# Attention front and chunk loop: other PSUM banks for the V projection, fewer vector operations in the state update, and a residual add moved to GpSimd

## What was changed

Three parts, in the attention alone. First, the V projection takes the four banks 2 to 5 (`p_py` and `p_fr`) in place of banks 0 to 3 (`p_pp` and `p_py`), and its record of evictions is shared with the Q and K projections: a bank of theirs now waits for the last reader of that bank, where before it waited for everything emitted on DVE so far, the scans and `s_ec` among it. Second, the state update adds the old state while it reads PSUM (two operations in place of two copies and an add), and scales all eight head pairs in one operation with a broadcast factor in place of eight operations. Third, the two adds into `s_xr` of each output tile go from DVE to GpSimd; the DVE operations that overwrite their input, and the copies into `s_V`, wait for GpSimd.

```diff
-                    bk = (2 * tt + hf) % 4
-                    if (2 * tt + hf) < 4:
-                        w0 = [(VE, pv[0]) if bk < 2 else (VE, pyf[bk - 2])]
-                    else:
-                        w0 = [(VE, v_evac[bk])]
+                    bk = 2 + (2 * tt + hf) % 4
+                    w0 = ([(VE, evac[bk])] if bk in evac else first_use(bk))
...
-                    v_evac[bk] = VE.n
+                    evac[bk] = VE.n
+                    if bk >= 4:
+                        G["fr_ve"][bk - 4] = VE.n
...
+            def first_use(bk):
+                if bk < 2:
+                    return [(VE, pv[0])]
+                if bk < 4:
+                    return [(VE, pyf[bk - 2])]
+                return [(SE, G["fr_se"].get(bk - 4, 0)),
+                        (VE, G["fr_ve"].get(bk - 4, 0))]
...
-                    if bank in evac:
-                        w0 = [(VE, evac[bank])]
-                    elif bank >= 4:
-                        w0 = [(SE, G["fr_se"].get(bank - 4, 0)), (VE, VE.n)]
-                    else:
-                        w0 = [(VE, VE.n)]
+                    w0 = ([(VE, evac[bank])] if bank in evac
+                          else first_use(bank))
...
-                      wait=([(TE, TE.n), (SE, yst[w])] if hf == 0 else ()),
+                      wait=([(TE, TE.n), (SE, yst[w]), (GE, GE.n)] if hf == 0
+                            else [(GE, GE.n)]),
...
-                O.add("v", lambda v, sl=sl, xsl=xsl: v.tensor_add(
+                O.add("g", lambda g_, sl=sl, xsl=xsl: g_.tensor_add(
                     s_xr[:, xsl + sl.start:xsl + sl.stop],
                     s_xr[:, xsl + sl.start:xsl + sl.stop],
                     s_nL[:, 512:1024]),
-                    wait=([(GX, xr_ep[w])] if hf == 0 else ()), inc=VE)
+                    wait=[(GX, xr_ep[w]), (VE, VE.n)], inc=GE)
...
-                wait=[(VE, VE.n)])
+                wait=[(VE, VE.n), (GE, GE.n)])
...
-                O.add("v", lambda v, par=par: v.tensor_copy(
-                    s_ht[0:64, :].rearrange("p (q o) -> p q o", o=C),
-                    p_st[64 * par:64 * (par + 1), :].rearrange(
-                        "p (q two o) -> p q two o", two=2, o=C)[:, :, 0, :]),
-                    wait=[(TE, st_mm), (VE, FR["ec_done"])], inc=VE)
-                O.add("v", lambda v, par=par: v.tensor_copy(
-                    s_ht[64:128, :].rearrange("p (q o) -> p q o", o=C),
-                    p_st[64 * par:64 * (par + 1), :].rearrange(
-                        "p (q two o) -> p q two o", two=2, o=C)[:, :, 1, :]),
-                    inc=VE)
+                for hp in range(2):
+                    O.add("v", lambda v, par=par, hp=hp, hs=hs: v.tensor_tensor(
+                        s_ht[64 * hp:64 * (hp + 1), :].rearrange(
+                            "p (q o) -> p q o", o=C),
+                        p_st[64 * par:64 * (par + 1), :].rearrange(
+                            "p (q two o) -> p q two o", two=2, o=C)[:, :, hp, :],
+                        s_h[hs][64 * hp:64 * (hp + 1), :].rearrange(
+                            "p (q o) -> p q o", o=C),
+                        ALU.add),
+                        wait=([(TE, st_mm), (VE, FR["ec_done"])]
+                              if hp == 0 else ()), inc=VE)
                 pstu[par] = VE.n
-                O.add("v", lambda v, hs=hs: v.tensor_add(
-                    s_ht[:], s_ht[:], s_h[hs][:]), inc=VE)
-                for p in range(8):
-                    O.add("v", lambda v, p=p, cc=cc, hn=hn: v.tensor_scalar_mul(
-                        s_h[hn][:, 64 * p:64 * (p + 1)],
-                        s_ht[:, 64 * p:64 * (p + 1)],
-                        s_ec[:, 64 * gp2 + 8 * cc + p:64 * gp2 + 8 * cc + p + 1]),
-                        inc=VE)
+                O.add("v", lambda v, cc=cc, hn=hn: v.tensor_tensor(
+                    s_h[hn][:].rearrange("p (q o) -> p q o", o=C),
+                    s_ht[:].rearrange("p (q o) -> p q o", o=C),
+                    s_ec[:, 64 * gp2 + 8 * cc:64 * gp2 + 8 * cc + 8]
+                    .unsqueeze(2).broadcast_to([TILE, 8, C]),
+                    ALU.mult), inc=VE)
```

More of the change, by code:

```diff
@@ L349, in finish, with bank6 @@
             s_done = SE.n
-            v_evac = {}
+            evac = {}
+            def bank6(b, n):
+                return p_fr[b - 4][:, 0:n] if b >= 4 else bank_ap(b, n)
+            def first_use(bk):
[5 more added lines that the diff above has]
+                        (VE, G["fr_ve"].get(bk - 4, 0))]
             for tt in range(nt):
                 for hf in range(2):
-                    bk = (2 * tt + hf) % 4
-                    if (2 * tt + hf) < 4:
-                        w0 = [(VE, pv[0]) if bk < 2 else (VE, pyf[bk - 2])]
-                    else:
-                        w0 = [(VE, v_evac[bk])]
+                    bk = 2 + (2 * tt + hf) % 4
+                    w0 = ([(VE, evac[bk])] if bk in evac else first_use(bk))
                     for j in range(8):
                         O.add("t", lambda t, tt=tt, j=j, hf=hf, bk=bk: t.matmul(
-                            bank_ap(bk, 512),
+                            bank6(bk, 512),
                             s_xlnT[:, 512 * j + TILE * tt:512 * j + TILE * (tt + 1)],
@@ L368, in finish @@
                         s_V[:, 1024 * tt + 512 * hf:1024 * tt + 512 * (hf + 1)],
-                        bank_ap(bk, 512)),
+                        bank6(bk, 512)),
                         wait=[(TE, TE.n), (GE, GE.n)], inc=VE)
-                    v_evac[bk] = VE.n
+                    evac[bk] = VE.n
+                    if bk >= 4:
+                        G["fr_ve"][bk - 4] = VE.n
             v_done = VE.n
@@ L411, in finish @@
             rp = [0]
-            evac = {}
-            def bank6(b, n):
-                return p_fr[b - 4][:, 0:n] if b >= 4 else bank_ap(b, n)
             def proj_qk(s_w, s_dst, s_scale, skip, winmajor):
```

## The computation

```python
x = x + attn(_layernorm(x, axis=-1), Wq, Wk, Wv, Wg, Wo, gamma, beta)
x = x + ffn(_layernorm(x, axis=-1), w_gate, w_up, w_down)

# attn: q, k, v = heads(x @ Wq.T), heads(x @ Wk.T), heads(x @ Wv.T)
#       a = sigmoid(heads(x @ Wg.T))
def step(h, inp):
    q_t, k_t, v_t, a_t = inp
    h = a_t[..., None] * h + k_t[..., None] * v_t[..., None, :]
    y_t = jnp.einsum('bhd,bhde->bhe', q_t, h)
    return (h, y_t)
#       out = _layernorm(y, gamma, beta) @ Wo.T

# ffn:  h = silu(x @ wg.T) * (x @ wu.T);  out = h @ wd.T
```

## Baseline

| | |
|---|---|
| time, median of 3 runs | 1678.08 us (1673.74 to 1678.79) |
| the profiled execution | 1674.26 us |
| its span on the slowest core | 1672.6 us |
| PE busy | 943.7 us (56%) |
| DVE busy | 586.9 us (35%) |
| ACT busy | 329.7 us (20%) |
| POOL busy | 136.1 us (8%) |
| the chain that ended last | PE 50%, DVE 22%, DMA 10%, issue 6%, ACT 6% |

### Its profile

How to read it: one execution, slowest core, us unless ns; L and a number is a source line. 1 busy time by engine, 2 the same in 40 slices (tenths; PEclk the granted TensorE clock), 3 DMA queues, 4 the chain that set the end, 5 groups by cost and what they waited for, 6 DMA issues and landing times.

```text
span 1672.6 us, 18383 instructions; the slowest of 8 cores (1663.6 to 1672.6 us)
## 1 busy us (share of the span) xinstructions
PE 943.7 (56%) x5892; PEld 444.9 (27%) x5892; DVE 586.9 (35%) x1216; ACT 329.7 (20%) x686; POOL 136.1 (8%) x193
## 2 busy tenths in 40 slices
PE   0134627346173561735617331001999999999997
PEld 0012303222022220323203220000444444444443
DVE  0013452564526645275442773430111121211111
ACT  0034410352104521054210211210111111110000
POOL 1000000110001100010000100000111111101110
PEclk9966768668595685856858565555999999999999
DMA  9820200421012310122101013579344343412222
GB/s 142 141 64 25 39 0 1 90 82 57 0 24 73 76 57 0 25 81 69 54 0 26 26 51 107 125 141 129 35 41 39 33 44 38 39 26 101 101 101 88
DMA packets 144301, 100.02 MB, mean 60 GB/s; under 512 B 123344, under 2 KB 123344, under 8 KB 144208
## 3 DMA queue, kind: packets, MB, share of 16 engines
q0 software_dynamic: 72816, 81.02, 24.0%
q1 hardware_dynamic: 71392, 17.83, 5.5%
HBM read 93.86 MB, written 16.78 MB: 66 GB/s over the span
## 4 chain that ended last, share of the span: by engine, by line
PE 50%; DVE 22%; DMA 10%; issue 6%; ACT 6%; another core or an unknown queue 4%; DVEq 1%; ACTq 0%; SPq 0%; POOL 0%; POOLq 0%
PE p_g L841 10%; PE p_d L880 10%; PE p_u L854 10%; DVE s_nL L380 6%; DMA s_x2T<-s_a 4%; DVE s_h L624 4%; PE p_pp L431 4%; PE p_fr L329 3%; PE p_py L431 3%; DMA s_wd<-wdi 3%; DVE s_y L676 2%; PE p_pp L360 2%; PE p_fr L431 2%; PE p_py L360 2%
## 5 line engine op out<-in xcount | busy, mean ns | idle before, releaser
L841 PE MATMUL p_g<-s_x2T,s_wgu 128*128 128x512 bf16 x768 | 183.1, 382 | 154.9 <-DMA s_wgu<-wui 154.9
L854 PE MATMUL p_u<-s_x2T,s_wgu 128*128 128x512 bf16 x768 | 181.4, 379 | 0.0
L860 DVE SCALAR_TENSOR_TENSOR s_hff<-p_u,s_act 128x512 bf16<-128x512 f32 x96 | 66.4, 692 | 293.7 <-PE p_u L854 262.1
L880 PE MATMUL p_d<-s_wd,s_hff 128*128 128x512 bf16 x768 | 165.9, 379 | 1.2 <-DVE s_hff L860 1.2
L841 PEld LDWEIGHTS p_g<-s_x2T,s_wgu 128*128 128x128 bf16 x768 | 75.4, 98 | 246.7 <-issue 157.1
L431 PE MATMUL p_pp<-s_xlnT,s_wq 128*128 128x512 bf16 x128 | 43.0, 503 | 150.7 <-DVE s_ec L398 146.3
L650 PE MATMUL p_py<-s_V,s_P 64*64 64x64 bf16 x256 | 29.8, 237 | 151.6 <-DVE s_P L586 151.6
L847 ACT ACTIVATE s_act<-p_g 128x512 f32<-128x512 f32 x96 | 57.3, 597 | 270.1 <-PE p_g L841 270.1
L329 PE MATMUL p_fr<-s_xlnT,s_wg 128*128 128x512 bf16 (+1 forms) x320 | 76.7, 400 | 58.7 <-ACT s_S L339 27.3
L380 DVE TENSOR_TENSOR_SCAN s_nL<-s_S 128x64 f32<-128x64 bf16 x288 | 89.7, 311 | 47.1 <-ACT s_Er L394 17.1
L880 PEld LDWEIGHTS p_d<-s_wd,s_hff 128*128 128x128 bf16 x768 | 75.1, 98 | 92.0 <-issue 1.7
(11 more groups left out here) (107 smaller groups left out, 1157.1 us busy)
## 6 DMA issues: line engine op xcount, KB each, us to landing
s_x<-x2d POOLq DMA_DIRECT2D x32, 512.0 KB, 4.8
s_x<-xs POOLq DMA_DIRECT2D x18, 512.0 KB, 3.8
s_xr<-xs POOLq DMA_DIRECT2D x16, 512.0 KB, 3.7
x2d<-s_xr POOLq DMA_DIRECT2D x16, 512.0 KB, 2.9
out<-s_x POOLq DMA_DIRECT2D x16, 512.0 KB, 3.0
s_wd<-wdi POOLq DMA_DIRECT2D x1, 6144.0 KB, 46.7
s_wgu<-wgi POOLq DMA_DIRECT2D x24, 256.0 KB, 4.9
s_wgu<-wui POOLq DMA_DIRECT2D x24, 256.0 KB, 5.6
```

Of the source, the lines that this page charges most:

```text
L841: addD("t", lambda t, buf=buf, t4=t4, j=j, pb=pb: t.matmul(p_g[pb][:], s_wgu[buf][:, TILE * j:TILE * (j + 1)], s_x2T[:, 2048 * j + 512 * t ...
L854: addD("t", lambda t, buf=buf, t4=t4, j=j, pb=pb: t.matmul(p_u[pb][:], s_wgu[buf][:, 1024 + TILE * j:1024 + TILE * (j + 1)], s_x2T[:, 2048 ...
L860: addD("v", lambda v, hc=hc, t4=t4, pb=pb: v.scalar_tensor_tensor(s_hff[:, 2048 * hc + 512 * t4:2048 * hc + 512 * (t4 + 1)], p_u[pb][:], S ...
L880: addD("t", lambda t, ts=ts, buf=buf, hf=hf, hcc=hcc: t.matmul(p_d[buf][:, 512 * hf:512 * (hf + 1)], s_hff[:, 2048 * hcc + TILE * ts:2048 ...
```

## Forecast, written ahead of the run

No attention engine is busy throughout; a chain that changes engine by stretch sets the end. Savings of 64 + 8 + 36 + 24 + 3 + 15 = 150 us gave 1528 us, range 1495 to 1570 us.

## Timing with the edit

The kernel now needs 9.6% less time.

The changed kernel takes 1515.81 us (median of 8 runs, 1514.05 to 1520.84) against 1677.48 us before in the same runs: 0.9043 of it, interval 0.9029 to 0.9056, 162 us faster.

The account below looks back on a forecast made before the run.

Parts of the forecast that it names:

- Q and K projections: Attention, after s_ec: ten blocks remain instead of sixteen, saving 16 us in each of four groups, 64 us, plus about 8 us in warm-up.
- The warm-up's share: Q and K projections in the warm-up: about 8 us saved, besides the 64 us from the four groups.
- State update: Attention chunks: 3 us less, 36 times, partly in slack; 36 us in three spliced groups, 24 in the last, 3 in warm-up.
- the sharpest claim: State update in three spliced groups: only four of eight updates count, the others fall into slack behind ACT's layer norms; 36 us.
- V projection: End of a group: on new banks it follows the output projection, starting 5 us earlier, three times, 15 us.
- The adds on GpSimd: Residual adds of output tiles: one 0.8 us operation less on DVE, about one us of wait added; zero gain.
- The feared case: GpSimd adds stand behind its transfers, waiting up to 5.50 us: 32 DVE stalls, 176 us, 1704 us; unlikely, 0.03 for slower.

## Looking back

### Why the prediction was right

The prediction gave 1528 us and a range of 1495 to 1570 us; the kernel takes 1515.8 us. The main cause of the gain is that six blocks of the Q projection no longer wait for the scans: with that one wait put back the kernel is 71 us slower, 0.9468 of the kernel before in place of 0.9043. The cheaper state update comes close behind: with the old one put back it is 66 us slower. By the traces every term of the sum came out within 5 us of what was predicted; inside two of them an error one way met an error the other way.

- **Q and K projections, predicted 16 us in each of four groups and 8 us in the warm-up.** The reasoning held: ten blocks instead of sixteen lie behind the exponentials, the first of them at the slow rate again (a granted clock of 0.50, the level of 1.2 GHz, in the first 3.6 us), since PE had stood idle for 26.66 us. The stretch to the last eviction shrank from 38.8 to 21.8 us, 17.0 us. With the old wait put back the groups took 17.2 us more each, and the first was reached 20.7 us later, 72 us in all by the medians of the eight cores. The warm-up's share was mis-sized: about 3 us, not 8 us. Its K projection does end 13.5 us earlier, but PE restarts in the next group only 2.5 to 3 us earlier. In the warm-up ScalarE's four layer norms end last, from 154.05 to 180.0 us in the chain of waits, and take the rest of the gain. The prediction had found this very chain in the later groups and did not look for it here. That the term still comes out at the predicted 72 us is luck in part: groups at 17 us in place of 16 us cover the warm-up.
- **State update, predicted 60 us in the groups and 3 us in the warm-up, not 107 us for 36 updates of 3 us.** An update takes 2.4 us (three operations at 0.79 us) where it took 5.3 us, and there are 36 of them. That half of them fall into slack in the three groups with spliced work (the next group's layer norms and gate blocks, run inside the chunk loop) was the sharpest claim, and it was tested both ways. With all 36 put back the kernel lost 66 us, 13.7 us in each of these groups (12 us predicted), 23.5 us in the last (24 us) and nothing in the warm-up (3 us); with 12 of them put back in chunks 2 to 5 of these groups it lost 6 to 8 us of 36. The trace shows what ends the stretch between them: from ACT's first statistics, through four layer norms and their transposes, to the output projection it is 35.6 us before and after. The slack was not total, since the third pair's last update also releases ACT for the gate blocks: the stretch with that wait got 1.8 us shorter. With the 12 old updates ACT came to the fourth pair's statistics 2.4 us late in the first group, and PE's clock behind that decided what was seen of it: 0.2, 5.9 and 1.0 us in the three groups of one core.
- **V projection, predicted 5 us in each of three groups.** With the V projection back on the old banks the kernel took 0.9137 of before, and the change 0.8975 on the same chip, 26 us between them. On cores with the same clock the new banks gave 6.7 us a group, 20 us in all; the other 6 us were seen only where cores ran at a lower granted clock, and their cause is open. What the term lacked: on the old banks PE was idle for 5.31 us, and then ran its next 16 matmuls in 5.29 us and not in 3.62 us. The idle time was counted, the slow restart was not, though the kernel before shows it too: its first 16 matmuls there take 5.02 us. The Trainium skill has this in "TensorE: Matmul & The Clock Gate", section "Why this matters for your kernels": gaps between bursts send the array back to its lower clock. The trace agrees: the granted clock is 0.53 in the first 3.6 us behind the gap and 1.00 after that, and the idle 5.31 us cost 7.0 us. Not every such gap has this price here: with 12 old updates put back, a gate block behind 3.66 us of idle ran in 3.61 us.
- **The adds on GpSimd, predicted zero.** With them back on VectorE the kernel took 0.9028 of before (0.9004 to 0.9051), which cannot be told from the change. An add takes GpSimd 1.26 us and VectorE 0.69 us, and VectorE has to wait for it, 1.65 us with the hand-over, because the next operation overwrites its input. The Trainium skill, "GPSIMD Engine Reference", section "Elementwise — side-by-side cycle accounting", gives GpSimd 1.96 times VectorE's time for an add of 2048 elements; here it is 1262 to 692 ns, 1.82 times for 512. The feared case, a wait on transfers in GpSimd's queue, came up small, once in each of three groups: VectorE waited 2.43, 2.24 and 2.24 us for two copies that stood in GpSimd's queue behind the load of a tile, in a stretch that has slack. The adds themselves began about 0.2 us after their input was ready.

The parts, each undone alone, give 72 us, 65 us and 20 us by the traces, with nothing for the adds: 157 us of the 162 us measured. They were undone one at a time, so what they share is not known better than that.

### What to carry to other kernels

A wait on everything that an engine has been given so far is cheap to write and dear where a long serial stretch lies in it: let a PSUM bank wait for its own last reader, and the matmuls fill the stretch. Before a saved operation is counted, find the chain that ends last between the same two events; of twelve updates put back where another engine ended last, 36 us of work, 6 to 8 us showed. And an engine's idle time in front of matmuls can cost more than its length: 5.31 us of it cost 7.0 us here.

### What was not expected of the hardware

Scaling 128x512 elements with a factor broadcast along 64 of them took VectorE 0.69 us, the same as the plain add; eight operations of 64 elements took 2.79 us, 0.36 us from one start to the next at 0.26 us each. So did the add that reads PSUM in f32 and SBUF in bf16 and writes half the partitions: 0.69 us, the same as the copy it replaced. On the second chip the cores had granted clocks of 0.79 to 0.82 from run to run of the kernel with the old V banks, and in one run two cores of a die had 0.815 and 0.816 beside two at 0.792 and 0.794; at 0.816 on average core 1 ran eight V blocks with an eviction every 1.73 us, while core 3, at 0.794, went from 1.73 to 2.10 us in the middle of the same eight.
